# The end of a state-space stage: C of the last unit in a bank of its own, last product and sums in four pieces, projection split, one group product for the norm

**Trace summary.** The page is one execution under the profiler, slowest core; times in us unless marked ns, Lnnn a source line. Parts: engine busy times, 40 slices in busy tenths (PEclk is TensorE's granted clock), DMA queues, the critical chain, the costliest instruction groups (busy, mean ns, idle before and its releaser), DMA issues.

```text
span 2413.3 us, 23887 instructions; the slowest of 8 cores (2407.7 to 2413.3 us)
## 1 busy us (share of the span) xinstructions
PE 1796.1 (74%) x6962; PEld 818.7 (34%) x6962; DVE 2237.4 (93%) x2232; ACT 1406.6 (58%) x2325; POOL 2042.9 (85%) x656
## 2 busy tenths in 40 slices
PE   0667777776777776776777676777569899799888
PEld 0212222222222222222222222222125455598777
DVE  3399999999999999999999999999969999799878
ACT  0567666777766776767676767677532222365422
POOL 1299999999999999999999999998949899666466
PEclk9888888888888888888888888888779999899899
DMA  5566677666677765666676667676610000000001
GB/s 164 80 112 101 121 114 107 125 105 99 113 118 107 119 117 96 104 126 108 109 128 98 101 117 115 108 121 111 104 42 0 0 1 1 1 13 13 12 27 44
DMA packets 123250, 205.28 MB, mean 85 GB/s; under 512 B 23664, under 2 KB 28912, under 8 KB 122096
## 3 DMA queue, kind: packets, MB, share of 16 engines
q1 hardware_dynamic: 120288, 202.27, 48.9%
q10 hardware_dynamic: 2832, 1.49, 0.3%
HBM read 12.83 MB, written 4.19 MB: 7 GB/s over the span
## 4 chain that ended last, share of the span: by engine, by line
POOL 23%; DVE 18%; issue 16%; PE 15%; SPq 11%; ACT 11%; DMA 6%; ACTq 0%; POOLq 0%; DVEq 0%
PE bank L446 15%; POOL arena L1061 13%; SPq L371 9%; DMA arena<-arena 5%; POOL over L1080 5%; DVE arena L1248 5%; DVE v_part L1386 3%; ACT bank L768 3%; DVE arena L1256 3%; POOL over L1083 3%; SPq L386 2%; POOL over L1086 1%; ACT L839 1%; DVE stats L1138 1%; ACT bank L842 1%
## 5 line engine op out<-in xcount | busy, mean ns | idle before, releaser
L1248 DVE TENSOR_TENSOR_SCAN arena<-bank,state,arena 128x512 f32<-128x512 f32 x1024 | 1225.7, 1262 | 6.9 <-POOL arena L1061 6.2
L1061 POOL TENSOR_TENSOR arena<-arena 128x2048 f32<-128x2048 f32 x255 | 1149.8, 4540 | 60.6 <-DMA arena<-arena 60.6
L768 ACT ACTIVATE bank<-arena,a_neg 128x512 f32<-128x512 f32 x1024 | 699.5, 688 | 420.3 <-DVE arena L1248 412.1
L446 PE MATMUL bank<-arena,w_early 128*128 128x512 f32 x960 | 546.0, 693 | 66.0 <-ACT arena L824 34.0
L1071 POOL TENSOR_TENSOR arena<-arena 128x2048 f32<-128x2048 f32 x96 | 433.7, 4517 | 85.2 <-ACT state L754 80.8
L446 PE MATMUL bank<-arena,w_c 128*128 128x512 f32 x704 | 399.7, 704 | 124.5 <-DVE arena L1264 122.6
L446 PE MATMUL bank<-arena,sum_sel 128*32 128x512 f32 x2048 | 294.3, 671 | 214.0 <-DVE arena L1256 210.3
L1256 DVE TENSOR_TENSOR arena<-arena,bank 128x2048 f32<-128x2048 f32 x160 | 362.7, 2267 | 16.5 <-PE bank L446 16.3
L446 PEld LDWEIGHTS bank<-arena,w_early 128*128 128x128 f32 x960 | 198.2, 221 | 424.2 <-issue 379.3
L446 PEld LDWEIGHTS bank<-arena,w_c 128*128 128x128 f32 x704 | 156.1, 227 | 322.8 <-issue 164.7
L446 PE MATMUL bank<-v_part,w_hl 128*128 128x256 f32 x1728 | 224.1, 289 | 19.3 <-DVE v_part L1386 19.2
(11 more groups left out here) (142 smaller groups left out, 1882.5 us busy)
## 6 DMA issues: line engine op xcount, KB each, us to landing
arena<-arena SPq DMA_DIRECT2D x512, 256.0 KB, 4.8
arena<-arena SPq DMA_DIRECT2D x768, 64.0 KB, 3.9
xres<-in_x SPq DMA_DIRECT2D x8, 1024.0 KB, 21.6
out<-arena SPq DMA_DIRECT2D x16, 256.0 KB, 2.0
arena<-over SPq DMA_DIRECT2D x32, 64.0 KB
arena<-in_w SPq DMA_DIRECT2D x2, 576.0 KB, 5.9
arena<-in_conv_rows ACTq DMA_DIRECT2D x1, 512.0 KB
arena<-in_t_rot SPq DMA_DIRECT2D x1, 512.0 KB, 5.2
```

What stands on the lines that cost most here:

```text
L446: return pe.matmul(dst, lhs, rhs, start=start, stop=stop)
L768: act.activation(da_ps[i % DA_BANKS][:, :], delta_rep[h][:, d, :], ACT.Exp, scale=a_neg[:, QUADS * k + d:QUADS * k + d + 1]).then_inc(S["d ...
L1061: pool.tensor_tensor(chain[q % X_BUFS], du_rep[h], b_sb[g].unsqueeze(1).broadcast_to([C, QUADS, T]), ALU.mult).then_inc(S["drive_ready"], 1)
L1248: dve.tensor_tensor_scan(x, da_ps[i % DA_BANKS][:, :], x, state[:, QUADS * k + d:QUADS * k + d + 1], ALU.mult, ALU.add).then_inc(S["scan_r ...
```

**Starting point.**

| | before |
|---|---|
| time, median of 2 runs | 2413.94 us (2413.76 to 2414.13) |
| time of the profiled execution | 2415.13 us |
| its span, slowest core | 2413.3 us (cores 2407.7 to 2413.3) |
| mean granted TensorE clock by core | 0.885 to 0.887 |
| VectorE busy | 2237.4 us (93%) |
| GpSimd busy | 2042.9 us (85%) |
| TensorE matmuls busy | 1796.1 us (74%) |
| ScalarE busy | 1406.6 us (58%) |

**Computes.**

```python
def _gn(v, G=32, eps=1e-5):
    ...
    m = jnp.mean(g, axis=(2, 3, 4), keepdims=True)
    s = jnp.var(g, axis=(2, 3, 4), keepdims=True)
    return ((g - m) / jnp.sqrt(s + eps)).reshape(v.shape)

# layer 0, after its layer norm, projection xz, short convolution and silu (u):
    def step(h, xs):
        d_t, B_t, C_t, u_t = xs
        dA = jnp.exp(d_t[..., None] * A)
        h = dA * h + (d_t * u_t)[..., None] * B_t[:, None, :]
        y = jnp.einsum('bdn,bn->bd', h, C_t)
        return (h, y)
    ...
    y = y + u * D
    y = y * jax.nn.silu(z)
    return y @ W_out.T

# layer 1: 36 kernel values of each pixel, by a 3x3 convolution, applied to its patch
    kernel = lax.conv_general_dilated(x, w_kg, (1, 1), ...) + b_kg[None, :, None, None]
    out = (patches * kernel[:, :, None]).sum(axis=3).reshape(b, c, h, w)
    out = lax.conv_general_dilated(out, w_pw, (1, 1), 'VALID', feature_group_count=G, ...)

x = x + _L0(_gn(x)); x = x + _L1(_gn(x)); x = x + _L2(_gn(x)); x = x + _L3(_gn(x))
```

**Change tried.**

- C of the last unit (255) is broadcast into bank 4 (`mid_ps[0]`), right after C of unit 254.
- The last product is four products of 128 x 512, each with a signal; the sums of each quarter wait for their own piece.
- The projection is a function of the half. For the last tile, x and half 0 come ahead of the last sums in TensorE's order, and half 1 after the last gate.
- The norm of layer 1 sends the raw sums of both moments through one group product, and takes the variance from those; ScalarE then reads it from SBUF.
- TensorE gets three products of 128 x 512 ahead of the group product and two after it (`keep_clock`); nothing reads their result.
- The zero row of the first window is written ahead of the norm.

```diff
+            def keep_clock(n):
+                for _ in range(n):
+                    mm(bank[3][:, :], ident, square[:, :])
+
             def group_norm(layer):
                 s = layer + 1
                 pe.wait_ge(S["mv_ready"], s)
+                if layer == 1:
+                    mm(work0[:, 0:2], groupmat, totals).then_inc(S["gmean_ps"], 1)
+                    return
...
             def bcast_c(q):
                 t, k = divmod(q, UNITS)
                 pe.wait_ge(S["dts_ready"], t + 1)
-                if vectored(q):
+                if q == NUNITS - 1:
+                    pe.wait_ge(S["du0_ready"], TILES)
+                elif vectored(q):
                     pe.wait_ge(S["prod_ready"], vectored(q))
-                mm(c_ps[:, :], c_sel[:, k % GROUPS, :], dts[t % 2]).then_inc(S["cbc_ready"], 1)
+                mm((mid_ps[0] if q == NUNITS - 1 else c_ps)[:, :], c_sel[:, k % GROUPS, :], dts[t % 2]).then_inc(S["cbc_ready"], 1)
...
                     pe.wait_ge(S["pprod_ready"], pooled(q + 1))
-                else:
+                elif q < NUNITS - 1:
                     pe.wait_ge(S["prod_ready"], vectored(q + 1))
                 for d in range(QUADS):
+                    if q == NUNITS - 1:
+                        pe.wait_ge(S["last_prod"], d + 1)
                     m = mm(y_ps[h][32 * d:32 * (d + 1), :], sum_sel[:, :], chain[q % X_BUFS][:, d, :],
                            start=False, stop=(n == GROUPS - 1))
                 m.then_inc(S["sums_done"], 1)
+
+
+            def project(t, h):
+                pe.wait_ge(S["gate_done"], HALVES * t + h + 1)
+                if h == 0:
+                    pe.wait_ge(S["du1_ready"], min(t + 3, TILES))
+                    mm(mid_ps[1][:, :], ident, px(t), stop=False)
+                m = mm(mid_ps[1][:, :], w_out[:, h, :], zs[t % ZS_BUFS][:, h, :], start=False, stop=(h == 1))
+                if h == 1:
+                    m.then_inc(S["proj_ready"], 1)
...
                 q = unit(w)
-                if q and not on_pool(q):
+                if q and not on_pool(q) and q < NUNITS - 1:
                     bcast_c(q)
+                if q == NUNITS - 2:
+                    bcast_c(q + 1)
                 for q in (w - 2, w - 1):
                     if unit(q) is not None and due(q) == w:
                         sums(q)
+                if w == NUNITS:
+                    project(TILES - 1, 0)
...
                 t = tile_at(w, "project")
                 if t is not None:
-                    pe.wait_ge(S["gate_done"], HALVES * (t + 1))
-                    pe.wait_ge(S["du1_ready"], min(t + 3, TILES))
-                    mm(mid_ps[1][:, :], ident, px(t), stop=False)
-                    for h in range(HALVES):
-                        m = mm(mid_ps[1][:, :], w_out[:, h, :], zs[t % ZS_BUFS][:, h, :], start=False, stop=(h == 1))
-                    m.then_inc(S["proj_ready"], 1)
+                    if t < TILES - 1:
+                        project(t, 0)
+                    project(t, 1)
...
+            keep_clock(3)
             pe.wait_ge(S["kernels_in"], KERNELS_IN)
             group_norm(1)
+            keep_clock(2)
...
             def group_norm(layer):
                 s = layer + 1
-                act.wait_ge(S["gvar_ps"], s)
-                act.activation(glog, gvar_ps, ACT.Ln, bias=eps_gn).then_inc(S["glog_ready"], 1)
+                if layer == 1:
+                    act.wait_ge(S["gvar_ready"], s)
+                    act.activation(glog, gvar, ACT.Ln, bias=eps_gn, scale=-1.0 / (H * W)).then_inc(S["glog_ready"], 1)
...
+            act.activation(win[0][:, 0, 1:W + 1], ident, ACT.Copy, scale=0.0)
             group_norm(1)
...
             def moments():
-                done = S["totals_ready"]
-                dve.tensor_reduce(totals, tile_sums[:, :, :], mybir.AxisListType.X, ALU.add).then_inc(done, 1)
-                dve.wait_ge(done, 1)
-                dve.tensor_scalar(mv, totals, 1.0 / (H * W), None, ALU.mult).then_inc(done, 1)
-                dve.wait_ge(done, 2)
-                dve.tensor_tensor(dmean, mv[:, 0:1], neg_mean, ALU.add).then_inc(done, 1)
-                dve.wait_ge(done, 3)
-                dve.tensor_scalar(neg_dmean, dmean, -1.0, None, ALU.mult).then_inc(done, 1)
-                dve.wait_ge(done, 4)
-                dve.scalar_tensor_tensor(out=mv[:, 1:2], in0=dmean, scalar=neg_dmean, in1=mv[:, 1:2], op0=ALU.mult,
-                                         op1=ALU.add).then_inc(S["mv_ready"], 1)
+                dve.tensor_reduce(totals, tile_sums[:, :, :], mybir.AxisListType.X, ALU.add).then_inc(S["mv_ready"], 1)
+                dve.wait_ge(S["gmean_ps"], 2)
+                dve.wait_ge(S["neg_ready"], 2)
+                dve.tensor_scalar(dmean, work0[:, 0:1], (H * W) ** -0.5, shift_scaled, ALU.mult,
+                                  ALU.add).then_inc(S["gmean_ready"], 1)
+                dve.wait_ge(S["gmean_ready"], 3)
+                dve.scalar_tensor_tensor(out=gvar, in0=dmean, scalar=dmean, in1=work0[:, 1:2], op0=ALU.mult,
+                                         op1=ALU.subtract).then_inc(S["gvar_ready"], 1)
+                dve.tensor_scalar(gmean, work0[:, 0:1], 1.0 / (H * W), None, ALU.mult).then_inc(S["gmean_ready"], 1)
+                scale_shift(2)
...
                 x = chain[q % X_BUFS]
+                if q == NUNITS - 1:
+                    for d in range(QUADS):
+                        dve.tensor_tensor(x[:, d, :], x[:, d, :], mid_ps[0][:, :], ALU.mult).then_inc(S["last_prod"], 1)
+                    return
                 dve.tensor_tensor(x, x, c_ps[:, :].unsqueeze(1).broadcast_to([C, QUADS, T]),
                                   ALU.mult).then_inc(S["prod_ready"], 1)
```

More of the change, by code:

```diff
@@ L193, in build @@
         neg_mean, neg_dmean, totals, dc_shift = cols[:, 56:57], cols[:, 57:58], cols[:, 58:60], cols[:, 60:61]
+        shift_scaled = cols[:, 61:62]
         conv_w = cols[:, 32:40].rearrange("p (h k) -> p h k", h=HALVES)
@@ L306, in build @@
         names = """weights_in kernels_in late_in prep_pool prep_dve prep_pe prep_act
-            stats_done neg_ready totals_ready mv_ready gmean_ps gmean_ready gvar_ready gvar_ps glog_ready grstd_ready
+            stats_done neg_ready totals_ready mv_ready last_prod gmean_ps gmean_ready gvar_ready gvar_ps glog_ready grstd_ready
             gshift_ready g_ready cen_ready sq_ready var_ready lnv_ready rs_ready hist_done xn_ready
@@ L742, in group_norm @@
                 s = layer + 1
-                act.wait_ge(S["gvar_ps"], s)
-                act.activation(glog, gvar_ps, ACT.Ln, bias=eps_gn).then_inc(S["glog_ready"], 1)
+                if layer == 1:
+                    act.wait_ge(S["gvar_ready"], s)
+                    act.activation(glog, gvar, ACT.Ln, bias=eps_gn, scale=-1.0 / (H * W)).then_inc(S["glog_ready"], 1)
+                else:
+                    act.wait_ge(S["gvar_ps"], s if layer == 0 else s - 1)
+                    act.activation(glog, gvar_ps, ACT.Ln, bias=eps_gn).then_inc(S["glog_ready"], 1)
                 act.wait_ge(S["glog_ready"], s)
@@ L861, in keep_squares @@
                 act.wait_ge(S["x0_upd"], t + 1)
-                act.wait_ge(S["neg_ready"], 1)
+                act.wait_ge(S["neg_ready"], 2)
                 act.wait_ge(S["xn_ready"], min(t + 4, TILES))
@@ L890, in high_kernels, with fill_window @@
                 act.activation(hl[p][:, :], bank[3][:, :], ACT.Identity, bias=b_kg).then_inc(S["kh_ready"], 1)
-            def fill_window(dst, t):
+            def fill_window(dst, t, skip_first=False):
                 first, last = int(t == 0), WIN_ROWS - int(t == TILES - 1)
                 for r in range(WIN_ROWS):
-                    if not first <= r < last:
+                    if not first <= r < last and not (skip_first and r == 0):
                         act.activation(dst[:, r, 1:W + 1], ident, ACT.Copy, scale=0.0)
@@ L906, in window1 @@
                     act.wait_ge(S["prod1_ready"], TAPS * (t - WINS1 + 1) + BC_BANKS)
-                fill_window(win[t % WINS1], t).then_inc(S["win1"], 1)
+                fill_window(win[t % WINS1], t, skip_first=True).then_inc(S["win1"], 1)
             for t in range(WINS1 - 1):
@@ L1172, in moments, with scale_shift @@
             def moments():
-                done = S["totals_ready"]
-                dve.tensor_reduce(totals, tile_sums[:, :, :], mybir.AxisListType.X, ALU.add).then_inc(done, 1)
-                dve.wait_ge(done, 1)
-                dve.tensor_scalar(mv, totals, 1.0 / (H * W), None, ALU.mult).then_inc(done, 1)
-                dve.wait_ge(done, 2)
-                dve.tensor_tensor(dmean, mv[:, 0:1], neg_mean, ALU.add).then_inc(done, 1)
-                dve.wait_ge(done, 3)
-                dve.tensor_scalar(neg_dmean, dmean, -1.0, None, ALU.mult).then_inc(done, 1)
-                dve.wait_ge(done, 4)
```

(19 more changed lines are left out.)

**Predicted.** One dependent chain of some 30 us through VectorE, TensorE and ScalarE was taken as the bound, no engine full. Savings 1.5 + 1.9 + 1.7 - 0.7 + 0.3 + 2.7 = 7.4 us gave 2406.5 us, range 2403 to 2411.5 us.

**Outcome.** About level: a run takes 0.28% less time than it did.

| | before | after |
|---|---|---|
| time, median | 2414.37 us (17 runs) | 2407.13 us (18 runs) |
| ratio after to before | | 0.9972, 95% interval 0.9964 to 0.998 |
| time of the profiled execution | 2415.13 us | 2414.42 us |
| its span, slowest core | 2413.3 us | 2412.6 us (cores 2401.2 to 2412.6) |

The kernel became faster by 0.28%, 4.8 to 8.7 us by the interval. In the profiled execution after, cores 4 and 5 were granted a clock of only 0.81 from 2320 us on (core 1: 1.00) and took 7 to 9 us longer behind the stretch in question than the others, so the two spans must not be compared.

What follows compares the result with a forecast made beforehand.

Steps and rivals of the forecast that it cites:

- The clock: First six passes of the window's convolution: 5.49 us at the lower clock; 2.7 us go if filling products hold it.
- The rival that I had named: Low clock at the filling products: they last 5.5 us, hold the norm up 3.5 us; about 2415 us, no separate chance.
- The norm: Reduction to shift, 3.84 us: four small VectorE operations, one product and its round trip go, 1.7 us less.
- 0.31 us for the zero row: Zero row of the first window comes off the chain, 0.31 us less, counted as 0.3 us in the sum.
- 0.7 us given back by filling: Three products ahead of the group product outlast the 1.6 us up to the reduction, costing 0.7 us.
- The projection: Gate to ScalarE's copy, 2.94 us for six passes: two passes of six remain, 1.9 us less.
- The last product: Last unit's product waits 1.63 us for C; with C in another bank, 1.5 us saved, not 2.5 us.
- the two terms: Last product, 1.5 us, and projection, 1.9 us, added as separate savings between the product and ScalarE's copy.

**Why the prediction was right in its total, and where it missed.**

Forecast were 2406.5 us, and the median is 2407.13 us; the forecast gain was 7.4 us, and the ratio of 0.9972 makes it 6.8 us (4.8 to 8.7 us). The main cause of the gain is the one that had the largest term: five matrix products whose result nobody reads keep TensorE at its upper clock level over the norm. With the filling products taken out of the changed kernel the first convolution of the next layer took 5.36 instead of 2.88 us; put alone into the old kernel they brought it from 5.51 to 2.88 us and shortened the stretch from the second last product to the next layer's first GpSimd addition by 2.85 us, half of the 5.64 us that the whole change takes off it. Whole spans point the same way, on cores of dies with a mean clock of 0.885 or more: 2410.2 us before, 2403.1 us with the change, 2407.5 us with the change without filling, 2408.0 us with the filling alone. So filling is worth 2.2 us by itself and 4.4 us on top of the rest; the 2.5 us by which this is more than in the stretch (1.9 us) come behind it, and no cause of them was tried.

**The clock, 2.7 us forecast if the filling products hold it: right.** 2.63 us were measured. The two levels were readable in the old kernel: the same six passes took 5.49 us behind the norm and 2.74 us a little later. The Trainium skill, page "TensorE: Matmul & The Clock Gate", section "What's actually happening", says that the gate follows how busy the array has been recently, and that "the default state is throttled, and activity releases the throttle". The traces here agree: with TensorE busy for 0.46 us in four the granted clock fell from 1.00 to 0.50, and with the filling products it stayed at 1.00. The rival that I had named, a low clock at the filling products themselves, did not come: on core 4 the clock rose at about 1773.4 and they started at 1776.52. With C moved alone it rose only at about 1778.2, as the first of them started, so the margin is small.

**The norm, 1.7 us less, 0.31 us for the zero row, 0.7 us given back by filling: right within 0.1 us in sum.** Reduction to first window fell from 3.73 to 2.46 us, 1.27 us against 1.3 us. Its parts were both somewhat too large: without the filling products the norm took 2.09 us, so the shortened chain and the zero row bring 1.64 us (forecast 2.0), and filling takes back 0.37 us (forecast 0.7). In the old norm filling cost nothing, as five small VectorE operations take longer than the filling products.

**The projection, 1.9 us less behind the last gate: right as an interval.** 3.63 us became 1.91 us, 1.72 us less, which is four passes of 0.43 us. The forecast had taken two thirds of 2.94 us, an interval that holds more than the six passes (2.6 us).

**The last product, 1.5 us: this step failed.** I had written that with C in another bank "the four pieces should end near 1774.7", and counted 1.5 of 2.5 us, as half the projection now comes ahead of the last sums. Nothing of it came: 6.24 us between the last two gates became 6.20 us. The pieces do end early, 3.07 us behind the start of the gate before the last, but TensorE comes to the last sums only 5.48 us behind it on core 4, 4.46 us on core 0. I had named both the half projection and the low clock, and then taken off 1 us for the two without working it out: its four passes take TensorE 3.48 us on core 4 and 2.46 us on core 0, where the clock rose halfway. With the last product back in one instruction the interval was 6.13 us, so the four pieces bring nothing here.

**And the two terms are not separate.** From the gate before the last to ScalarE's copy, in us:

| | projection whole, behind the last gate | half of it ahead of the last sums |
|---|---|---|
| C waits for the product before it | 9.87 (kernel before) | 9.94 |
| C in a bank of its own | 10.86 | 8.11 |

The left column has the last product in one instruction, the right one in four; in the last cell that makes no difference (8.04 us with one).

Split and pieces alone gain nothing, since C's two passes at the low clock, 2.05 us, stand in TensorE's way, and behind them eight sum passes of an earlier unit (253) that the waiting C holds up; with C in its own bank these ran in idle time ahead of the gate before the last. C moved alone makes it 1 us worse: the gate comes earlier, at 4.94 us, but TensorE then waits more, its clock stays at 0.50, and the six passes of the projection take 4.3 to 5.5 us. Only together do they bring 1.76 us, where the prediction had 3.4 us in two independent terms: the path that it had priced was VectorE's, and the one that ended last was TensorE's list of passes. With half the projection behind the last sums instead of ahead of them the same interval took 7.52 us, so the order chosen costs 0.6 us.

That the total fits in spite of this is partly luck. The stretch gave 5.64 of the 7.4 us forecast for it, and about 1.3 us that no term of the prediction held came later in the kernel, by one profile of each kernel: 0.5 us of it lies in layer 1 and goes with the clock there (last section); for the rest no cause was found, and single cores differ by up to 3 us behind the stretch.

**What to carry to other kernels.**

Where a serial chain of small operations ends a stage, look at the granted clock of the matmuls behind it: here five products that nobody reads brought the convolution 2.63 us, and they cost nothing where they ended before the engine that hands over did, 0.37 us where they ended after it. At a stage's end count TensorE's passes at the clock that it has there, on one list with everything else that it must do before the last result; a producer that gets faster brings nothing while that list is longer. Count with a wait also what stands behind it in the engine's order: the C that waited here held up eight passes of another unit. Changes that move work of one engine are to be tried together as well as alone: two that gained nothing or lost 1 us alone gained 1.8 us together.

**What the runs showed that I had not expected.**

An earlier gate can come with a lower clock. With C moved alone TensorE's last sums came earlier and its six projection passes ran 0.85 us each (core 0), where in the kernel before they ran at the upper level, 0.43 us each, and ScalarE's copy came 2.94 us behind the end of the gate.

The time at which the clock rises also lies behind a part of the gain after the stretch. In layer 1 VectorE mixes weights at one point and TensorE stands still for 6.4 us, in both kernels; behind it the clock is low. Windows view of the kernel before, core 1, where TensorE starts again at 1881.14:

```profile
1880.00:1884.00 4.00, 2.86 (x7) 1.97 (x7) 4.00 (x7) 0.69 (x1) 1.40 (x2) 0.50 0.00 0
1884.00:1888.00 4.00, 4.00 (x11) 2.03 (x10) 2.54 (x5) 0.29 (x1) 1.97 (x1) 0.75 0.00 0
```

and of the change, core 1, where it starts again at 1870.44:

```profile
1869.00:1873.00 4.00, 2.56 (x5) 1.84 (x6) 4.00 (x8) 0.69 (x1) 1.40 (x2) 0.50 0.00 0
1873.00:1877.00 4.00, 4.00 (x11) 2.04 (x10) 3.01 (x5) 0.60 (x1) 2.27 (x1) 0.89 0.00 0
```

A mean of 0.75 over four microseconds is 2 us at the lower level, one of 0.89 is 0.9 us, so the low clock lasted to about 1886.0 before, 4.9 us after the restart, and to about 1873.9 after, 3.5 us after it. The 1.4 us at half speed are 0.7 us of work, and from the first to the last addition on GpSimd layer 1 took 270.6 us before on average and 269.7 to 270.1 us after on seven cores; on core 0, where the low clock lasted for 6.0 us after the restart, it took 271.2 us. The other kernels bear this out. Over the 64 cores of all eight profiles the low clock after this restart lasted from 2.9 to 6.0 us (PEclk over quarters of a microsecond) and layer 1 took 269.7 to 271.2 us; the two go together with a correlation of 0.97, and each us of low clock goes with 0.49 us of layer 1. The means:

| | low clock after the restart, us | layer 1, us |
|---|---|---|
| kernel before | 4.67 | 270.58 |
| before, with filling products alone | 3.75 | 270.14 |
| change without filling products | 4.28 | 270.41 |
| change | 3.65 | 270.02 |

Why the clock rose earlier in some kernels than in others was not tried and stays open.

On cores 4 and 5 the profile after shows a third level, 0.81, from 2320 us on. The Trainium skill, page "TensorE: Matmul & The Clock Gate", section "Seeing it yourself", tells of such a level, 13/16, when three or more cores of a die run dense matmuls; 13/16 is 0.8125, so the trace agrees with the level. By the page the whole die goes to it; here cores 6 and 7 of the same die were granted 1.00 from 2340 us on while cores 4 and 5 stayed at 0.81, and the measurement decides. No run here shows what set it off.
